# First convolution ahead of the gate centring with its bias last, VectorE's setup reordered, and the short scatter tile in the middle, in a mixture-of-experts audio block

**Profile.** How to read it: one execution, slowest core, us unless ns; L and a number is a source line. 1 busy time by engine, 2 the same in 40 slices (tenths; PEclk the granted TensorE clock), 3 DMA queues, 4 the chain that set the end, 5 groups by cost and what they waited for, 6 DMA issues and landing times.

```text
span 593.2 us, 10905 instructions
## 1 busy us (share of the span) xinstructions
PE 490.9 (83%) x3134; PEld 437.6 (74%) x3134; DVE 375.8 (63%) x1652; ACT 333.4 (56%) x838; POOL 301.5 (51%) x203
## 2 busy tenths in 40 slices
PE   4899998899999999999999999999675676663300
PEld 4688897688999999999999998898664676652200
DVE  5677789976667997767779976779942223221100
ACT  1666665546677767666676778876443443433200
POOL 2000000000266666766667666677766676777775
PEclk9999999989999999999999999999889778986555
DMA  6112111052244436444444464445364434333332
GB/s 222 41 52 54 41 43 37 7 166 57 58 82 78 68 29 147 82 78 78 89 76 61 52 128 76 71 69 91 30 130 62 55 52 56 33 32 29 34 29 25
DMA packets 64219, 40.08 MB, mean 68 GB/s; under 512 B 7244, under 2 KB 63906, under 8 KB 63906
## 3 DMA queue, kind: packets, MB, share of 16 engines
q0 software_dynamic: 26624, 12.07, 22.2%
q1 hardware_dynamic: 37537, 27.33, 16.8%
HBM read 20.93 MB, written 18.45 MB: 66 GB/s over the span
## 4 chain that ended last, share of the span: by engine, by line
PE 58%; POOL 14%; issue 10%; DMA 8%; DVE 6%; ACT 1%; SPq 1%; POOLq 1%; ACTq 0%; DVEq 0%
POOL out L357 14%; PE bank L546 13%; PE bank L417 8%; PE bank L505 7%; DMA out<-y,tab_idx 7%; PE bank L476 6%; PE bank L460 4%; PE bank L583 4%; PE bank L564 4%; PE bank L446 4%; PE bank L492 3%; PE bank L386 3%; PE bank L433 2%; DMA w_sb<-in_L_ffn_w 1%; POOLq L250 1%
## 5 line engine op out<-in xcount | busy, mean ns | idle before, releaser
L357 POOL DMA_INDIRECT out<-y,tab_idx x192 | 298.2, 1553 | 280.2 <-issue 202.9
L546 PE MATMUL bank<-pick,xn 128*128 128x184 f32 x768 | 135.3, 335 | 8.0 <-DVE pick L1110 8.0
L546 PEld LDWEIGHTS bank<-pick,xn 128*128 128x128 f32 x768 | 130.0, 203 | 8.6 <-DVE pick L1110 8.6
L739 ACT ACTIVATE y<-bank,tab_gate 128x128 f32<-128x128 f32 (+1 forms) x192 | 56.2, 363 | 74.6 <-DMA out<-y,tab_idx 72.1
L1119 DVE SCALAR_TENSOR_TENSOR gelu_in<-u_sq,u 128x368 f32<-128x368 f32 x64 | 34.5, 540 | 82.0 <-ACT u_sq L720 82.0
L386 PE MATMUL bank<-bias_rows,chooser 96*128 96x384 bf16 (+1 forms) x128 | 45.0, 351 | 49.4 <-ACT y L739 47.4
L417 PE MATMUL bank<-w_tok_sb,xT 128*128 128x128 f32 x576 | 71.1, 279 | 0.0
L417 PEld LDWEIGHTS bank<-w_tok_sb,xT 128*128 128x128 f32 x576 | 70.3, 196 | 1.0 <-issue 0.2
L701 ACT ACTIVATE xgT<-bank 128x368 f32<-128x368 f32 x64 | 29.9, 478 | 69.0 <-PE bank L546 69.0
L1110 DVE TENSOR_SCALAR pick<-chosen,token_of_row 128x736 f32<-128x736 f32 x96 | 54.0, 618 | 13.0 <-DMA chosen<-slots_scratch 13.0
L583 PE MATMUL bank<-w_sb,hidT 128*128 128x128 f32 (+1 forms) x384 | 58.8, 294 | 0.0
(11 more groups left out here) (106 smaller groups left out, 681.5 us busy)
## 6 DMA issues: line engine op xcount, KB each, us to landing
chosen<-slots_scratch SPq DMA_DIRECT2D x32, 368.0 KB, 4.0
xT<-in_x SPq DMA_DIRECT2D x32, 187.5 KB, 3.3
out<-h SPq DMA_DIRECT2D x32, 128.0 KB
out<-y,tab_idx POOLq DMA_INDIRECT x192, 3.3
w_sb<-in_L_ffn_w SPq DMA_DIRECT2D x2, 1024.0 KB, 6.4
out<-h SPq DMA_DIRECT2D x32, 58.5 KB
slots_scratch<-slots SPq DMA_DIRECT2D x4, 69.0 KB, 2.6
w_tok_sb<-in_L_tok_weight SPq DMA_DIRECT2D x1, 192.0 KB, 2.5
```

Of the source, the lines that this page charges most:

```text
L357: pool.indirect_dma_start(out=out_rows, out_offset=bass.IndirectOffsetOnAxis(ap=tab_idx[group % 2][0:n, tt, expert:expert + 1], axis=0), i ...
L546: last = mm(ps_f[part][:, i * QUAD * CAP:(i + 1) * QUAD * CAP].rearrange("p (e s) -> p e s", e=QUAD), xn2[:, n // PAIRS % XN2_GROUPS, n % ...
L739: last = A(y[half][f % 2][0:n, tt, :], ps_y[0:n, tt * P:(tt + 1) * P], ACT.Copy, scale=tab_gate[group % 2][0:n, tt, expert:expert + 1])
```

**Starting point.**

| | before |
|---|---|
| median of three runs | 599.28 us (595.48 to 599.71) |
| profiled execution, its own time | 594.97 us |
| its span in the trace | 593.2 us |
| TensorE matmul busy | 490.9 us, 83% |
| VectorE busy | 375.8 us, 63% |
| ScalarE busy | 333.4 us, 56% |
| GpSimd busy | 301.5 us, 51%, of it scatters 298.2 us |
| first load of tokens issued | 1.20 us |
| first and last scatter start | 158.8 us and 586.5 us |

**Task.**

```python
def tok(x, weight, bias):                      # (32, 375, 128) -> (32, 373, 128)
    padded = concatenate([x[:, i:i + 373] for i in range(3)], axis=-1)
    return relu(einsum('btf,of->bto', padded, weight) + bias)
def attn(x, W_qk, W_v, b_v):
    scores = einsum('bid,de,bje->bij', x, W_qk, x) / sqrt(128) + (j - i) * 0.5
    p = softmax(where(j > i, -inf, scores))
    return einsum('bij,bje->bie', p, einsum('bjd,ed->bje', x, W_v) + b_v)
def ffn(x, gate_weight, w1, b1, w2, b2):       # 16 experts, k = 46
    affinity = softmax(x @ gate_weight).transpose(0, 2, 1)
    gating, index = top_k(affinity, k)
    x_in = take rows index of x
    h = gelu(x_in @ w1 + b1)
    return scatter_add(zeros_like(x), index, gating * (h @ w2 + b2))
h = tok(x, ...)
h = h + attn(layernorm(h), ...)
h = h + ffn(layernorm(h), ...)
```

**Change tried.** Sequence 0's convolution and ReLU are called once before the gate's centring, on TensorE and on ScalarE; its nine products come first in each of its tiles, and the bias is added behind them, tile by tile, so that only then bias and chooser are waited for. For the other sequences nothing changes. VectorE clears the banks and constants ahead of the split of the first bias; the split of the gate's bias moves from the setup to the end of step 22, the first step with statistics, and the preparation for the experts from step 2 to step 26. The 368 slots of an expert are cut into 128, 112 and 128 instead of 128, 128 and 112; which tiles wait for which stays as it was.

```diff
--- before.py
+++ after.py
@@ -54,7 +54,8 @@
     RSQRT_MAGIC = 1597463007.0 + 0.5 * (2.0 ** 31 - 2.0 ** 23) - 2.0 ** 31
     assert ROUNDS == 6 and TILES == 3 and D == P and G * E == P and 2 * P < SLOTS <= 3 * P and G == PAIRS
     XCOLS = SP + CTX - 1
-    ROWS = [P, P, SLOTS - 2 * P]
+    ROWS = [P, SLOTS - 2 * P, P]
+    ROW_START = [0, P, SLOTS - P]
     SW = [P * (t + 1) for t in range(TILES)]
     SO = [0, P, 3 * P]
     BIASES = 2 + E
@@ -64,8 +65,8 @@
 
 
     MEETS_TILES = [[u for u in range(TILES)
-                    if (u * P) // CAP <= (min(t * P + P, SLOTS) - 1) // CAP
-                    and (t * P) // CAP <= (min(u * P + P, SLOTS) - 1) // CAP] for t in range(TILES)]
+                    if ROW_START[u] // CAP <= (ROW_START[t] + ROWS[t] - 1) // CAP
+                    and ROW_START[t] // CAP <= (ROW_START[u] + ROWS[u] - 1) // CAP] for t in range(TILES)]
 
     out_rows = out.rearrange("b s d -> (b s) d")
 
@@ -399,8 +400,8 @@
                 mm(ps_y[0:BROWS, E:2 * E], b_v_sb[:, :].broadcast_to([P, BROWS]), gate, start=True, stop=True) \
                     .then_inc(v_gate_done, 1)
 
-            def convolve(b):
-                if not 0 <= b < B:
+            def convolve(b, begin=False):
+                if not 0 <= b < B or begin != (b == 0):
                     return
                 pe.wait_ge(x_loaded[b % X_BUFS], b // X_BUFS * 16 + 16)
                 if (b - 5) % G == 0 and 0 < b - 5 <= B:
@@ -408,14 +409,19 @@
                 bank_free((relu_done, b - 1, B))
                 if b == 0:
                     pe.wait_ge(w_tok_loaded, 16)
-                    pe.wait_ge(bias_ready, 1)
-                    pe.wait_ge(chooser_ready, 1)
                     pe.wait_ge(vec_setup, 3)
-                add_bias(ps_x, 0)
+                if b > 0:
+                    add_bias(ps_x, 0)
                 for tt in range(TILES):
                     for k in range(CTX):
                         last = mm(ps_x[:, tt * P:(tt + 1) * P], xT[b % X_BUFS][:, tt * P + k:tt * P + k + P],
-                                  w_tok_sb[:, k, :], start=False, stop=(k == CTX - 1), skip_group_check=True)
+                                  w_tok_sb[:, k, :], start=(b == 0 and k == 0), stop=(b > 0 and k == CTX - 1), skip_group_check=True)
+                    if b == 0:
+                        if tt == 0:
+                            pe.wait_ge(bias_ready, 1)
+                            pe.wait_ge(chooser_ready, 1)
+                        last = mm(ps_x[:, tt * P:(tt + 1) * P], chooser[:, 0, :], bias_rows[:, 0:D], start=False, stop=True,
+                                  skip_group_check=True)
                 last.then_inc(conv_done, 1)
 
             def transpose_xn(b):
@@ -526,7 +532,7 @@
                 for tt in range(TILES):
                     n = ROWS[tt]
                     col = tt * 2 * E
-                    last = tr(ps_q[0:n, col:col + 2 * E], slot_rows[:, tt * P:tt * P + n], ident[0:2 * E, 0:2 * E])
+                    last = tr(ps_q[0:n, col:col + 2 * E], slot_rows[:, ROW_START[tt]:ROW_START[tt] + n], ident[0:2 * E, 0:2 * E])
                 last.then_inc(tab_transposed, 1)
 
             def gather(n, part):
@@ -580,10 +586,11 @@
                 add_bias(ps_y, 2 + expert)
                 for tt in range(TILES):
                     n = ROWS[tt]
-                    last = mm(ps_y[0:n, tt * P:(tt + 1) * P], hidT[half][:, tt * P:tt * P + n], w2_sb[:, expert, :],
+                    last = mm(ps_y[0:n, tt * P:(tt + 1) * P], hidT[half][:, ROW_START[tt]:ROW_START[tt] + n], w2_sb[:, expert, :],
                               start=False, stop=True, skip_group_check=True)
                 last.then_inc(ffn2_done[half], 1)
 
+            convolve(0, begin=True)
             centre_gate()
 
             def step(j):
@@ -615,8 +622,8 @@
             def flat(t):
                 return t.rearrange("p a b -> p (a b)")
 
-            def relu(b):
-                if not 0 <= b < B:
+            def relu(b, begin=False):
+                if not 0 <= b < B or begin != (b == 0):
                     return
                 act.wait_ge(conv_done, b + 1)
                 if b >= H_BUFS:
@@ -740,6 +747,7 @@
                              scale=tab_gate[group % 2][0:n, tt, expert:expert + 1])
                 last.then_inc(y_ready[half], 1)
 
+            relu(0, begin=True)
             act.wait_ge(gate_centred, 1)
             A(w_all[:, D + E:D + 2 * E], ps_y[:, 0:E], ACT.Copy).then_inc(gate_copied, 1)
 
@@ -816,8 +824,6 @@
                 dve.wait_ge(bias_split, start + 4)
                 V.tensor_copy(bias_rows[rows(2), cols], bias_left[1][rows(2), cols]).then_inc(ready, 1)
 
-            dve.wait_ge(bias_loaded, 16 * PARTS)
-            split_bias(slice(0, D), 0, bias_ready)
             V.memset(bank[0][:, :], 0.0).then_inc(vec_setup, 1)
             V.memset(ps_y[:, :], 0.0).then_inc(vec_setup, 1)
             for i in range(MV_BUFS):
@@ -825,15 +831,18 @@
             V.memset(v[:, :, :, 0:1], 1.0)
             last = V.memset(rstd_h2[:, :, :, :], 1.0)
             last.then_inc(vec_setup, 1)
+            dve.wait_ge(bias_loaded, 16 * PARTS)
+            split_bias(slice(0, D), 0, bias_ready)
             dve.wait_ge(pool_setup, 4)
             V.tensor_scalar(dist[:, :, :], dist[:, :, :], SLOPE, None, ALU.mult).then_inc(vec_setup, 1)
             V.tensor_copy(token_of_row[:, :], token_of_row_i[:, :]).then_inc(vec_setup, 1)
 
-            dve.wait_ge(v_gate_done, 1)
-            V.tensor_copy(bias_raw[:, D:D + E], ps_y[0:BROWS, E:2 * E]).then_inc(bias_split, 1)
-            V.tensor_copy(w_all[:, D:D + E], ps_y[:, 0:E]).then_inc(v_gate_copied, 1)
-            dve.wait_ge(bias_split, 5)
-            split_bias(slice(D, D + E), 5, bias_ready)
+            def split_gate():
+                dve.wait_ge(v_gate_done, 1)
+                V.tensor_copy(bias_raw[:, D:D + E], ps_y[0:BROWS, E:2 * E]).then_inc(bias_split, 1)
+                V.tensor_copy(w_all[:, D:D + E], ps_y[:, 0:E]).then_inc(v_gate_copied, 1)
+                dve.wait_ge(bias_split, 5)
+                split_bias(slice(D, D + E), 5, bias_ready)
 
             def prepare_ffn():
                 choose_biases(2, BIASES)
@@ -1129,7 +1138,7 @@
                                        ALU.add, ALU.mult).then_inc(hid_ready[half], 1)
 
             def step(j):
-                if j == 2:
+                if j == 26:
                     prepare_ffn()
                 scale_logits(group_at(j - 26))
                 add_distance(j - 24, 0)
@@ -1183,6 +1192,8 @@
                 top_k(group_at(j - 27), 16)
                 top_k(group_at(j - 26), 2)
                 centre(j - 22)
+                if j == 22:
+                    split_gate()
                 top_k(group_at(j - 27), 17)
                 top_k(group_at(j - 26), 3)
```

**Outcome.** About level: a run takes 0.38% less time than it did.

| | before | after |
|---|---|---|
| median of 20 runs | 599.54 us (595.48 to 602.18) | 596.90 us (594.20 to 601.16) |
| profiled execution, its own time | 594.97 us | 594.20 us |
| its span | 593.2 us | 592.4 us |
| first statistics of VectorE | 14.54 us | 10.02 us |
| fourth convolution starts | 23.25 us | 19.74 us |

The ratio of after to before is 0.9962, 95% interval 0.9944 to 0.9980: 2.3 us less, between 1.2 and 3.4 us. The forecast was 5.4 us less, 593.9 us, with a range from 588 to 598 us.

A forecast was written before the change was run, and what follows sets the result against it. The prediction took the wait before the first statistics to bound the start and scatters to bound the end from about 412 us. Gains of 4.3 and 1.1 us sum to 5.4 us: 599.3 - 5.4 = 593.9 us, range 588 to 598.

The forecast's parts named there:

- first term: Kernel start: first statistics 4.7 us earlier, less 0.4 us for work moved between VectorE's steps, leaving 4.3 us.
- second term: Scatters at the end: the 112-row middle tile saves 0.08 us in about 14 of 29 expert periods, 1.1 us.
- First statistics 4.7 us earlier: Kernel start: VectorE's first statistics begin near 9.8 us instead of 14.54 us, after tokens, convolution, bias and ReLU.
- Only 0.4 us of it lost until the steady stage: After the start: gate's bias split (1.5 us) and late preparation (1.4 us) fall mostly into VectorE's idle time, costing 0.4 us.
- Moving the preparation to a later step: VectorE's start: the feed-forward preparation, which waited 2.44 us for weights before the first statistics, comes four steps later.
- The tile order worth 1.1 us: Scatters at the end: a shorter middle tile lands sooner, 0.08 us less for about 14 of 29 periods.
- The case in which the order costs 0.2 us a period: Scatter tail: full last tile lands too late, 29 periods lose 5.8 us, start wins 3 us: 602 us; slower by over 1%: 0.04.

**Why the prediction came out right in direction and too large in size.**

The main cause of the measured 2.3 us is the start: the first convolution no longer waits for the biases and the gate, VectorE no longer waits for the experts' weights ahead of the first statistics, and every stage up to the last convolution at 347 us runs 3.3 to 3.5 us earlier in the profiled executions. With the whole new start and the old tile order the kernel measured a ratio of 0.9971 (0.9948 to 0.9994), 1.7 us less. The new order of the scatter tiles alone measured 0.9993 (0.9968 to 1.0018), which can't be told from nothing. Together these make 2.1 us, and the whole change measured 2.3 us (1.2 to 3.4).

The step of the prediction that failed is its first term, 4.3 us from the start: 4.7 us at the first statistics, of which only 0.4 us were to be lost on the way to the steady stage. The profile shows 3.3 us at the last convolution, and the times with the new start alone show 1.7 us (0.4 to 3.1). The second term, 1.1 us from the tile order, measured 0.4 us (between 1.9 us less and 1.1 us more).

- **First statistics 4.7 us earlier: right.** They came 4.52 us earlier, at 10.02 instead of 14.54 us. The tokens landed at 3.83 us and not at 4.5 us; the first bias product waited until 6.07 us, as foreseen.
- **Only 0.4 us of it lost until the steady stage: wrong, it was 1.0 us at the fourth convolution and 1.2 us at the last.** The prediction looked for the loss in VectorE's list, where the gate's bias split and the preparation for the experts had gone. It is in TensorE's list. The first transpose stands behind the third convolution there, and the convolutions share one PSUM bank, so the third one also waits for the second ReLU. These rows show the normalised rows (xn), the third convolution and the transpose, first before, then after the change:

```profile
16.80 2.17 PE L417 MATMUL bank<-w_tok_sb,xT 128*128 128x128 f32 x18
17.73 1.26 ACT L633 ACTIVATE xn<-h,off,rstd_x 128x128 f32<-128x128 f32 x3 [1.24 <-DVE off L921]
19.05 0.55 PE L433 MATMUL bank<-ident,xn 128*128 128x128 f32 x3
```

```profile
13.20 1.26 ACT L640 ACTIVATE xn<-h,off,rstd_x 128x128 f32<-128x128 f32 x3
13.58 2.17 PE L417 MATMUL bank<-w_tok_sb,xT 128*128 128x128 f32 x18
15.59 0.49 PE L439 MATMUL bank<-ident,xn 128*128 128x128 f32 x3
```

  Before, the convolution and the rows were finished within 0.1 us of each other (18.97 and 18.99 us), so the statistics looked like the only limit. After, the rows were there at 14.46 us and the transpose started at 15.59 us, behind the convolution. With the second convolution in another bank, and nothing else changed, the third started 0.79 us earlier, the transpose as well, and the fourth convolution came 4.3 us earlier than before instead of 3.5 us. The Trainium skill says of TensorE, in "PSUM — Partial Sum Buffer", section "Engine vs sequencer instructions", that matmuls start and complete in program order. The trace agrees, with the transpose held for 1.1 us after its input was ready. The last 0.2 us went between 108 and 125 us, around an idle time of TensorE (2.79 us in the change) and the clock's fall behind it.
- **Moving the preparation to a later step: needed, but worth nothing by itself.** The idle 2.44 us before it was real. With that move alone, in one execution, the statistics came 0.66 us earlier and the first transpose not at all: it followed the third convolution again. In the change the move is what lets the early convolution count: the last of the experts' weights were issued at 6.97 us and took 8.7 us to land, until 15.7 us, and with the preparation in front the first statistics would have stood behind them.
- **The tile order worth 1.1 us: neither shown nor excluded.** The mechanism was as predicted: the wait for the middle tile fell from 4.16 to 4.08 us, and the full last tile became the limit. But that limit is at 5.98 us against 6.01 us before, 0.03 us and not 0.08 us a period, and the means of the last eight periods (5.96 to 6.02 us with the old order, 5.95 to 5.98 us with the new one) nearly overlap. Over some 29 periods 0.03 us make 0.9 us. The case in which the order costs 0.2 us a period, named as the way to a slower kernel, didn't happen.
- **What no term of the sum had: single executions move by more than the terms.** With the same instructions in front, the second convolution took 2.17 us in one profiled execution and 3.63 us in another, and all that followed came 3.5 or 1.6 us earlier than before. The kernel before with the late preparation met 3.96 us there and stood 1.9 us late for its whole length. The kernel before has a wander of its own, which the new start takes away: VectorE went on with the experts' weights at 14.42 us in its profile, at 15.01 us with the tile order changed and at 14.96 us with matmuls put in front. In the tail, between the last convolution and the last scatter, the seven other profiled executions stood between 1.3 us shorter and 3.0 us longer than the kernel before's, in both tile orders. This is why the last scatter of the change came 0.8 us earlier in its profile and not 3.3 us.

The Trainium skill says of the start of a kernel that the number of matmuls at the low clock differs from run to run of the same kernel ("TensorE: Matmul & The Clock Gate", section "What's actually happening"). The runs agree as far as they go: the rise came at 9.6 and at 14.1 us behind one and the same list of instructions, in two kernels that differ only in their scatter tiles.

What stays open: the start's 3.3 us in the profiles and the measured 2.3 us differ by 1.0 us, about the half-width of the interval (1.1 us). Whether the change meets the late rise of the clock more often than the kernel before, or loses a little more in its tail, can't be told from one profile each. The change with five matmuls of zeros in front points to the clock, as its steady stage came 4.7 us earlier than in the kernel before and it measured 6.3 us less (4.2 to 8.5), but it doesn't show it.

One part of the tail's wander can be seen. The last 28 periods of the scatters took 180.87 us in the change's profile and 178.58 us in the kernel before's, and three of them hold 1.9 of these 2.3 us: 7.94, 7.93 and 6.61 us, where the same periods before took 7.16, 7.49 and 5.95 us. In each of the three one 16 KB packet of an instruction queue lasted 1.2 to 1.4 us while the rows of a scatter were in flight; this is the DMA view of the change from 486 to 489 us, behind which the next first tile started 3.11 us after the last one instead of 2.2 to 2.4 us:

```profile
q0 software_dynamic: 142, 0.06, 31.2%
q8 instruction: 1, 0.02, 2.8%
```

The profiled execution of the kernel before had two such meetings, with gaps of 2.63 and 2.64 us. That the packet causes the delay was read from the coincidence and wasn't tried.

**What to carry to other kernels.**

When work is pulled ahead at the start, follow the list of every engine to the first instruction of the steady stage, and look for the second-longest chain: one that ends within 0.1 us of the longest takes over at once, and here it took 1 us of 4.5 us. Take the worth of such a change from a stage in which one engine has hardly a gap (here TensorE, busy for 370 of the 375 us from 22 to 397 us), and check the clock of the few microseconds before it, by the length of one and the same matmul, before a difference of 2 us is given to the edit. In a chain of landings that wait for one another, shortening the one that binds wins only the distance to the next, 0.03 us in the periods shown here and not the 0.08 us that the shorter tile saved.

**What the runs showed of the hardware that I had not expected.**

- Early matmuls can help or hurt. Five matmuls of zeros ahead of the change's first convolution made its transpose 1.4 us earlier, and the kernel measured 6.3 us less than the kernel before, where the change without them measured 2.3 us less. Twelve ahead of the gate's centring in the kernel before, with TensorE idle from 5.8 to 7.2 us behind them, came with a time 3 us longer: the granted clock fell to 0.50 for 3.4 us at 8.0 us and again at 21.6 us, and the second fall made six matmuls take 2.93 instead of 1.57 us. The two kernels differ in more than the number of matmuls, so which difference decides wasn't tried.
- The time from the first matmul to the rise of the clock was 5.2 to 5.8 us in four profiled executions without early matmuls (the kernel before, the change, the tile order alone, and the change with its second convolution in another bank) and 10.3 and 10.6 us in two others (the change with the old tile order, and the kernel before with the late preparation alone).
- In one of the eight profiled executions (the change with its second convolution in another bank) the clock didn't fall between 113 and 125 us, in the others it did for 3.4 us; across that stretch this execution gained 1.0 us on the kernel before.
